# Weight casts of a recurrent layer with a gated feed-forward: four gate slots, casts in halves and in another order, down and output weights kept from the first tile

## The diff under test

The gate/up slices get a fourth slot; the room comes from two scratch buffers, whose uses move into `sb_x5` and `sb_scr`. A ring matrix and a group of down weights are cast by two transfers each instead of one. The output weights (ring 6, 7) and all down weights are cast in tile 0 only and kept there; r and k are cast last in tile 1, v in tile 2, g in tile 3. The casts of tile 0 are issued in another order, with the first half of the down weights among the gate/up slices and the output weights behind them. The third and fourth output tiles of 128 rows get buffers of their own, in `sb_ke` and `sb_k`, so that the stores of all four are issued at the end of the tile, and nothing inside a tile waits for a store; the exponentials into `sb_ke` and the key copies of the next tile wait for them. The statistics of tile 0's first normalisation move from ScalarE and VectorE to VectorE alone.

```diff
-NGU = 3
+NGU = 4
 RING = ["r", "k", "v0", "v1", "g0", "g1", "o0", "o1"]
 LAST_CAST_GU = [1 + (h + h // 3) % 3 for h in range(NHC)]
-LAST_CAST_RING = [1, 2, 3, 1, 2, 3, 1, 2]
-LAST_CAST_WD = [[1, 2, 3, 1], [2, 3, 1, 2]]
+LAST_CAST_RING = [1, 1, 2, 2, 3, 3, 0, 0]
+LAST_CAST_WD = [[0, 0, 0, 0], [0, 0, 0, 0]]
...
-    sb_xntB = A("sb_xntB", [128, D], BF16)
-    sb_junk = A("sb_junk", [128, D], BF16)
...
-    xnt = [dT_f[:, 3072:4096], sb_xntB[:]]
+    xnt = [dT_f[:, 3072:4096], sb_x5[:].rearrange("p s t -> p (s t)")]
...
+    res = res + [b[:].rearrange("p h t -> p (h t)").bitcast(F32)
+                 for b in (sb_ke, sb_k)]
...
+    junk = sb_scr[:].rearrange("p s t -> p (s t)")
...
-                e.wait_ge(d_out[t % 2], 16 * (2 * it + 1))
-            e.dma_start(res[t % 2], x_d[s, ts, :]).then_inc(d_res[t % 2], 16)
+                e.wait_ge(t_mt, 4 * (it + 1))
+            e.dma_start(res[t], x_d[s, ts, :]).then_inc(d_res[t], 16)
 
         def store_out(it, t):
             s, ts = tok(it, t)
             e.wait_ge(v_out, 4 * it + t + 1)
-            e.dma_start(out_d[s, ts, :], res[t % 2]).then_inc(d_out[t % 2], 16)
+            e.dma_start(out_d[s, ts, :], res[t]).then_inc(d_out[t], 16)
...
-            keep_gu(it, 3)
-            keep_gu(it, 4)
+            if it == 0:
+                for hc in range(4):
+                    keep_gu(0, hc)
+            for hc in range(4, 10):
+                keep_gu(it, hc)
             keep_ring(it, 2)
-            keep_gu(it, 5)
             keep_ring(it, 3)
-            for g in range(4):
-                keep_gu(it, 6 + g)
-                keep_wd(it, 0, g)
-            for hc in range(10, 14):
+            for hc in range(10, 16):
                 keep_gu(it, hc)
             keep_ring(it, 4)
-            for hc in range(14, 18):
+            for hc in range(16, 19):
                 keep_gu(it, hc)
             keep_ring(it, 5)
-            for hc in range(18, 22):
+            for hc in range(19, 22):
                 keep_gu(it, hc)
-            keep_ring(it, 6)
-            keep_ring(it, 7)
             if nxt:
                 load_x(it + 1, 0)
                 load_x(it + 1, 1)
             keep_gu(it, 22)
             keep_gu(it, 23)
+            for g in range(4):
+                keep_wd(it, 0, g)
             load_res(it, 0)
             load_res(it, 1)
             if nxt:
                 load_x(it + 1, 2)
                 load_x(it + 1, 3)
+            keep_ring(it, 6)
+            keep_ring(it, 7)
+            if nxt:
+                for hc in range(4):
+                    keep_gu(it + 1, hc)
+                keep_ring(it + 1, 0)
+                keep_ring(it + 1, 1)
             for g in range(4):
                 keep_wd(it, 1, g)
-            store_out(it, 0)
             load_res(it, 2)
-            store_out(it, 1)
             load_res(it, 3)
-            for hc in range(3):
-                keep_gu(it + 1, hc)
-            keep_ring(it + 1, 0)
-            keep_ring(it + 1, 1)
-            store_out(it, 2)
-            store_out(it, 3)
-        e.wait_ge(d_out[0], 16 * 2 * N_MT)
-        e.wait_ge(d_out[1], 16 * 2 * N_MT)
+            for t in range(NST):
+                store_out(it, t)
+        for t in range(NST):
+            e.wait_ge(d_out[t], 16 * N_MT)
...
+        def cast_ring(it, j, p):
             if it > LAST_CAST_RING[j]:
                 return
...
+            if p:
+                e.dma_start(sb_ring[:, sl, 4:8], ring_src[j][:, 4:8],
+                            max_dma_last_dim=8192).then_inc(d_ring[sl], 16)
+                return
...
+            e.dma_start(sb_ring[:, sl, 0:4], ring_src[j][:, 0:4],
+                        max_dma_last_dim=8192).then_inc(d_ring[sl], 16)
...
+        def cast_wd(it, half, g, p):
             if it > LAST_CAST_WD[half][g]:
+                return
...
         cast_gu(0, 0)
+        ln_rstd(0, 0)
         e.dma_start(sb_wx0[:], wdr["w_x0"]).then_inc(d_x0w, 16)
+        ln_rstd(0, 1)
         cast_gu(0, 1)
-        ln_rstd(0, 0)
-        ln_rstd(0, 1)
+        ln_rstd(0, 2)
         e.dma_start(sb_wx2[:], wdr["w_x2"]).then_inc(d_x2w, 16)
-        ln_rstd(0, 2)
         ln_rstd(0, 3)
         e.dma_start(sb_ww1[:], wdr["w_w1"]).then_inc(d_x2w, 16)
         cast_gu(0, 2)
         cast_gu(0, 3)
+        cast_ring(0, 0, 0)
         cast_gu(0, 4)
+        cast_ring(0, 0, 1)
         cast_gu(0, 5)
         cast_gu(0, 6)
-        cast_ring(0, 0)
-        cast_gu(0, 7)
-        cast_gu(0, 8)
+        cast_ring(0, 1, 0)
         e.dma_start(sb_ww2[:], wdr["w_w2"]).then_inc(d_w2c, 16)
         e.dma_start(sb_u[:], wdr["w_u"]).then_inc(d_w2c, 16)
         e.dma_start(sb_smask[:], wdr["c_smask"]).then_inc(d_w2c, 16)
+        cast_gu(0, 7)
+        cast_ring(0, 1, 1)
+        cast_gu(0, 8)
         cast_gu(0, 9)
-        cast_ring(0, 1)
+        cast_ring(0, 2, 0)
         cast_gu(0, 10)
+        cast_ring(0, 2, 1)
         cast_gu(0, 11)
-        cast_ring(0, 2)
+        cast_ring(0, 3, 0)
         cast_gu(0, 12)
-        cast_ring(0, 3)
+        cast_gu(0, 13)
+        cast_ring(0, 3, 1)
         e.dma_start(sb_gnw[:], wdr["w_gnw"]).then_inc(d_gn, 16)
         e.dma_start(sb_gnb[:], wdr["w_gnb"]).then_inc(d_gn, 16)
+        cast_ring(0, 4, 0)
+        cast_gu(0, 14)
+        cast_ring(0, 4, 1)
+        cast_wd(0, 0, 0, 0)
+        cast_gu(0, 15)
+        cast_gu(0, 16)
+        cast_wd(0, 0, 0, 1)
+        cast_gu(0, 17)
+        cast_wd(0, 0, 1, 0)
+        cast_gu(0, 18)
+        cast_ring(0, 5, 0)
+        cast_wd(0, 0, 1, 1)
+        cast_gu(0, 19)
+        cast_ring(0, 5, 1)
+        cast_wd(0, 0, 2, 0)
+        cast_gu(0, 20)
+        cast_gu(0, 21)
+        cast_wd(0, 0, 2, 1)
+        cast_gu(0, 22)
+        cast_wd(0, 0, 3, 0)
+        cast_gu(0, 23)
+        cast_wd(0, 0, 3, 1)
         for it in range(N_MT):
             nxt = it + 1 < N_MT
             if it:
-                cast_gu(it, 3)
                 cast_gu(it, 4)
-                cast_ring(it, 2)
                 cast_gu(it, 5)
-                cast_ring(it, 3)
-                for g in range(4):
-                    cast_gu(it, 6 + g)
-                    cast_wd(it, 0, g)
-                for hc in range(10, 13):
+                cast_ring(it, 2, 0)
+                cast_gu(it, 6)
+                cast_ring(it, 2, 1)
+                cast_gu(it, 7)
+                cast_ring(it, 3, 0)
+                cast_gu(it, 8)
+                cast_ring(it, 3, 1)
+                for hc in range(9, 14):
                     cast_gu(it, hc)
-            cast_gu(it, 13)
-            cast_ring(it, 4)
-            for hc in range(14, 18):
-                cast_gu(it, hc)
-            cast_ring(it, 5)
-            cast_gu(it, 18)
-            cast_gu(it, 19)
-            if it == 0:
-                cast_wd(0, 0, 0)
-                cast_wd(0, 0, 1)
-            cast_gu(it, 20)
-            cast_gu(it, 21)
-            cast_ring(it, 6)
-            cast_ring(it, 7)
-            cast_gu(it, 22)
-            cast_gu(it, 23)
-            if it == 0:
-                cast_wd(0, 0, 2)
-                cast_wd(0, 0, 3)
+                cast_ring(it, 4, 0)
+                cast_gu(it, 14)
+                cast_ring(it, 4, 1)
+                for hc in range(15, 18):
+                    cast_gu(it, hc)
+                cast_ring(it, 5, 0)
+                cast_gu(it, 18)
+                cast_ring(it, 5, 1)
+                for hc in range(19, 24):
+                    cast_gu(it, hc)
+            else:
+                for j in (6, 7):
+                    cast_ring(0, j, 0)
+                    cast_ring(0, j, 1)
+                    cast_gu(1, j - 6)
             if nxt:
                 ln_rstd(it + 1, 0)
-                for hc in range(3):
+                for hc in range(0 if it else 2, 4):
                     cast_gu(it + 1, hc)
-                cast_ring(it + 1, 0)
-                cast_ring(it + 1, 1)
+                for j in (0, 1):
+                    cast_ring(it + 1, j, 0)
+                    cast_ring(it + 1, j, 1)
             for t in range(NST):
                 if nxt and t < 3:
                     ln_rstd(it + 1, t + 1)
                 gn_rstd(it, t)
                 if t == 1:
                     for g in range(4):
-                        cast_wd(it, 1, g)
+                        cast_wd(it, 1, g, 0)
+                        cast_wd(it, 1, g, 1)
...
-                e.wait_ge(d_x[j] if j < 2 else d_xp[j - 2], 16)
-                src = x_first[j]
-            else:
-                e.wait_ge(d_x[j % 2], 16 * (n // 2))
-                src = x_ln[j % 2]
-            if it:
-                e.wait_ge(p_ln, n - 3)
-            e.drain()
-            e.activation(out=sb_junk[:], in_=src, func=AF.Copy,
+            src = x_ln[j % 2]
+            e.wait_ge(d_x[j % 2], 16 * (n // 2))
+            e.wait_ge(p_ln, n - 3)
+            e.wait_ge(v_h, NHC * it)
...
+                e.wait_ge(d_out[2], 16 * it)
...
+            if it:
```

(95 more changed lines are left out.)

## The computation

```python
def reference(x, ...):                    # x: [16, 2048, 1024] float32
    xn = layernorm(x)
    s = attn(xn, ...)                     # rwkv6: chunks of 32, 4 heads, DK 128, DV 256
    g = silu(ffn(xn, w_gate, w_up, w_down))
    return x + s * g

def attn(x, ...):
    delta = shifted(x) - x                # the row before, minus this one
    x5 = tanh((x + delta * x0_mu) @ x0_w.T).reshape(B, L, 5, 32)
    mix = einsum('blnr,hnr->blnh', x5, x2_w) + x_bias      # five mixes: r, w, k, v, g
    r = (x + delta * r_mu) @ r_w.T                         # 512 wide
    w = tanh((x + delta * w_mu) @ w_w1.T) @ w_w2.T + w_b2
    k = (x + delta * k_mu) @ k_w.T                         # 512 wide
    v = (x + delta * v_mu) @ v_w.T                         # 1024 wide
    g = (x + delta * g_mu) @ g_w.T                         # 1024 wide
    o = chunk_rwkv6(r, k, v, -exp(w), bonus)
    return (groupnorm(o) * gn_w + gn_b) * silu(g) @ o_w.T

def ffn(x, ...):                          # hidden 3072; int32 weights times 1/127
    return (silu(x @ w_gate.T) * (x @ w_up.T)) @ w_down.T
```

## The kernel as it stood

| | |
|---|---|
| TensorE busy | 1752.8 us, 93% |
| VectorE, ScalarE, GpSimd busy | 58%, 26%, 9% |
| software queue (casts) | 81.70 MB written, 26.6% of 16 engines' span |
| sync engine's and ScalarE's hardware queues | q1: 77.69 MB, 11.7%; q10: 138.16 MB, 21.2% |

### One profiled run, no edit

How to read it: one execution, slowest core, us unless ns; L and a number is a source line. 1 busy time by engine, 2 the same in 40 slices (tenths; PEclk the granted TensorE clock), 3 DMA queues, 4 the chain that set the end, 5 groups by cost and what they waited for, 6 DMA issues and landing times.

```text
span 1888.5 us, 26669 instructions; the slowest of 8 cores (1871.5 to 1888.5 us)
## 1 busy us (share of the span) xinstructions
PE 1752.8 (93%) x9248; PEld 802.9 (43%) x9248; DVE 1092.3 (58%) x1881; ACT 482.1 (26%) x810; POOL 169.7 (9%) x350
## 2 busy tenths in 40 slices
PE   4978988698898998989999999999999999999997
PEld 2333443243443444434444444544454444544453
DVE  4445564264754566544666565764757465764845
ACT  1123311032211242112421143211431143211411
POOL 2210201011200002000020000100010000100000
PEclk9988989799998999989999999999999999999999
DMA  6989649987749875587554435364444525364322
GB/s 126 154 149 184 135 96 200 180 167 158 172 144 208 195 195 158 163 213 196 174 168 160 164 114 199 101 234 134 156 155 158 176 95 215 107 223 137 120 67 91
DMA packets 73361, 299.26 MB, mean 158 GB/s; under 512 B 8015, under 2 KB 8464, under 8 KB 66960
## 3 DMA queue, kind: packets, MB, share of 16 engines
q0 software_dynamic: 24128, 81.70, 26.6%
q10 hardware_dynamic: 29088, 138.16, 21.2%
q1 hardware_dynamic: 20016, 77.69, 11.7%
HBM read 335.19 MB, written 44.04 MB: 201 GB/s over the span
## 4 chain that ended last, share of the span: by engine, by line
PE 79%; DMA 14%; DVE 2%; issue 2%; ACT 1%; DVEq 1%; POOL 0%; ACTq 0%; SPq 0%; POOLq 0%
PE PB L1137 15%; PE PB L1142 15%; PE PB L1267 8%; PE PB L1256 7%; DMA sb_gu<-w_gu 7%; PE PB L1429 6%; PE PB L1405 6%; PE PB L1295 6%; DMA sb_wd<-w_fd 3%; PE PB L1365 3%; PE PB L1348 3%; PE PB L1165 3%; DMA out<-sb_xin 1%; DMA sb_wd<-kept_wd 1%; DMA sb_gu<-kept_gu 1%
## 5 line engine op out<-in xcount | busy, mean ns | idle before, releaser
L1137 PE MATMUL PB<-sb_xnT,sb_gu 128*128 128x512 bf16 x1536 | 384.6, 396 | 50.5 <-DMA sb_gu<-w_gu 46.2
L1142 PE MATMUL PB<-sb_xnT,sb_gu 128*128 128x512 bf16 x1536 | 370.5, 385 | 0.0
L782 DVE SCALAR_TENSOR_TENSOR sb_hall<-PB,sb_scr 128x512 bf16<-128x512 f32 x192 | 131.5, 689 | 388.4 <-ACT sb_scr L631 388.1
L631 ACT ACTIVATE sb_scr<-PB 128x512 bf16<-128x512 f32 x192 | 113.8, 597 | 666.4 <-PE PB L1142 666.3
L1137 PEld LDWEIGHTS PB<-sb_xnT,sb_gu 128*128 128x128 bf16 x1536 | 145.2, 100 | 259.0 <-issue 114.6
L1142 PEld LDWEIGHTS PB<-sb_xnT,sb_gu 128*128 128x128 bf16 x1536 | 152.9, 100 | 190.6 <-issue 16.8
L850 DVE SCALAR_TENSOR_TENSOR sb_xin<-PB,sb_xb,sb_dT 128x512 bf16<-128x512 f32 x320 | 217.4, 743 | 21.9 <-DMA out<-sb_xin 21.9
L1256 PE MATMUL PB<-sb_wd,sb_hall 128*128 128x512 bf16 x768 | 182.2, 387 | 20.8 <-DMA sb_wd<-w_fd 20.8
L1267 PE MATMUL PB<-sb_wd,sb_hall 128*128 128x512 bf16 x768 | 181.3, 385 | 7.1 <-DMA sb_wd<-w_fd 6.1
L1295 PE MATMUL PB<-sb_ring,sb_ogT 128*128 128x512 bf16 x512 | 117.5, 383 | 3.7 <-ACT sb_ogT L655 3.3
L640 ACT ACTIVATE sb_wc<-PB 128x512 bf16<-128x512 f32 x64 | 38.2, 597 | 317.3 <-PE PB L1267 317.3
(11 more groups left out here) (139 smaller groups left out, 1728.4 us busy)
## 6 DMA issues: line engine op xcount, KB each, us to landing
sb_gu<-kept_gu ACTq DMA_DIRECT2D x120, 512.0 KB, 4.0
sb_ring<-kept_ring ACTq DMA_DIRECT2D x41, 1024.0 KB, 6.4
sb_gu<-w_gu POOLq DMA_DIRECT2D x72, 512.0 KB, 8.7
sb_xin<-x SPq DMA_DIRECT2D x64, 512.0 KB, 6.2
sb_wd<-kept_wd ACTq DMA_DIRECT2D x41, 768.0 KB, 6.5
sb_wd<-w_fd POOLq DMA_DIRECT2D x23, 768.0 KB, 15.8
out<-sb_xin SPq DMA_DIRECT2D x32, 512.0 KB, 4.0
kept_gu<-sb_gu SPq DMA_DIRECT2D x24, 512.0 KB, 7.3
```

What stands on the lines that cost most here:

```text
L631: e.activation(out=sb_scr[:, p, :], in_=GB[p][:], func=AF.Silu, bias=0.0, scale=INV127).then_inc(a_silu, 1)
L782: e.scalar_tensor_tensor(out=sb_hall[:, hc, :], in0=UB[p][:], scalar=INV127, in1=sb_scr[:, p, :], op0=ALU.mult, op1=ALU.mult).then_inc(v_h, 1)
L1137: e.matmul(GB[p][:], sb_gu[:, sl, 0, c, :], sb_xnT[:, c, :], start=(c == 0), stop=(c == NC - 1))
L1142: i = e.matmul(UB[p][:], sb_gu[:, sl, 1, c, :], sb_xnT[:, c, :], start=(c == 0), stop=(c == NC - 1))
```

## Timing with the edit

Run time went down by 3.9%.

The changed kernel takes 1826.39 us (median; 1814.15 to 1865.88) beside 1893.13 us; the ratio is 0.961 (95% interval 0.954 to 0.968). Forecast were 1826 us and a range of 1798 to 1862. The profiled execution took 1834.1 us, on its slowest core, core 5, 1832.5; cores 4 to 7 span 1818.7 to 1832.5 us there, cores 0 to 3 1803.2 to 1814.7 us.

The account below looks back on a forecast made before the run. The prediction took weight casts to bound the first four tiles (135.9 us of excess) and TensorE the steady ones. Its terms gave 1893.9 - 50 - 20 = 1824 us, stated as 1826, range 1798 to 1862.

Parts of the forecast that it names:

- Casts out of tiles 1 to 3: Three intervals after tile 1's r projection: fewer casts and shorter waits cut 65.0 us of excess to about 15, gaining 50.
- 20 us at the start of tile 1: First interval, 70.9 us over a steady tile: its late part, at the start of tile 1, should give 20 us.
- nothing in tile 0: Tile 0 stays bound by its casts, its DMA share already 0.91 to 0.95, so no gain there.
- The strongest way to the other side: Tile 0: ten kept copies (8.4 MB, 24 us) and output casts delay down casts; end near 1900 us; chance of slower 0.05.
- Four output buffers: Tiles 1 to 3: four buffers end the mix's wait for output stores, their part of 16.4 us.
- Steady tiles keep their 213.7 us: Later tiles, bound by TensorE: the interval between r projections stays 213.7 us, no gain or loss.
- The sum: Whole kernel: 1893.9 - 50 - 20 = 1824 us, stated as 1826.

## Looking back

### Why the prediction was right

**The main cause.** The kernel is 3.9% faster because tiles 1 to 3 cast less: all down weights and the output weights are cast in tile 0 only. Taken alone, that new table of last casts made the kernel before 1.9% faster; taken out of the changed kernel it left 1.2% of the 3.9%. The other part came from the fourth gate/up slot (another 1.2 points on top of the table, 0.9 points lost when it alone was taken away) and from the order in which casts and stores are issued (about one point: the kernel before with table and slot reached a ratio of 0.970, the changed kernel with casts in whole transfers 0.956). In tile 1 no part does it alone: with the table alone TensorE waited 38.2 us there for gate/up casts, with the old table but slot and order 29.4 us, with table and slot in the old order 10.1 us, with all three 2.3 us. Which piece of the order matters, that of the casts or that of the stores on the sync queue, was not taken apart.

**Casts out of tiles 1 to 3, 65 us of excess to about 15, a gain of 50.** Right in mechanism and size: the three intervals after tile 1's r projection fell from 706.0 to 653.5 us on the slowest core, 52.5 us, and by 54.4 us by the medians of eight cores. The comparison that it rested on, that tile 1 would then cast about as much as tile 2 did, which hardly waited for gate/up casts, holds only with the slot and the order; the table alone gave 28.0 us there (37.0 by the medians). The clock followed: in tile 1's gate/up part it had been 0.88 and is 0.98 and then 1.00.

**20 us at the start of tile 1, and nothing in tile 0.** It was 14.6 us on the slowest core and 12.1 by the medians, somewhat less than said, and the place was wrong. From tile 0's r projection to the second half of its g projection the time fell from 118.5 to 104.6 us; from there to tile 1's r projection it stayed, 166.1 and 165.4. Tile 0 casts the same bytes in both, but their order lets them arrive when they are needed: gate/up waits before 300 us fell from 20.7 to 7.4 us. The old table with slot and order kept this gain (tile 1's r projection at 343.1 us), the table alone had none of it (366.4 us). It is the order more than the slot: by the medians of eight cores this part of tile 0 took 118.0 us before, 118.8 with table and slot in the old order, 107.8 in the new order with three slots and 104.2 with four.

**The strongest way to the other side, down casts of tile 0 held back by the output casts and the copies' stores.** It happened, in part. Waits for down casts in tile 0 rose from 7.7 to 29.2 us, one of them 18.5 us. In the same stretch, from tile 0's g projection to tile 1's r, gate/up waits fell from 17.0 to 2.3 us, so that the stretch kept its length and the start of tile 1 gave nothing. In the changed kernel, from 187 to 262 us, queue (packets, MB, share of 16 engines) and issues (engine, count, KB each, median us to landing):

```profile
q0 software_dynamic: 2230, 7.03, 60.3%
q1 hardware_dynamic: 1817, 9.72, 39.3%
...
kept_ring<-sb_ring SPq DMA_DIRECT2D x4, 1024.0 KB, 17.9
sb_wd<-w_fd POOLq DMA_DIRECT2D x8, 384.0 KB, 30.3
kept_wd<-sb_wd SPq DMA_DIRECT2D x4, 768.0 KB, 8.1
```

The 16 DMA engines are full; stores of copies, residual loads and the like on the sync queue have 39.3% of them, where in the same part of tile 0 before they had 11.4%, and a cast of 384 KB takes 30.3 us to land, where 768 KB had taken 14.3. Before, these casts were also issued when the queues had run empty (no packet from 227.0 to 233.5 us); here earlier casts, those of the k weights among them, were still under way. The Trainium skill, "DMA: Bandwidth & Descriptors", section "Queues, rings and completion order", says that each engine goes round the queues that have work, a packet at a time. The trace agrees with that so far as both queues moved data in every 10 us of this stretch; no run here shows the turns. The granted clock of the stretch is 0.73, between the levels of 1.2 and 2.4 GHz, and 0.50 in the 18.8 us in which TensorE did next to nothing; the down matmuls before that wait took 379 ns, those behind it up to 634.

How much of this goes with the stores can be read from the changed kernel with the old table put back: its tile 0 casts the same weights in the same order, output casts included, but stores no copy of down or output weights. Waits for down casts in its tile 0 were 13.4 us, and a cast of 384 KB landed after 18.4 us (median from 177 to 262 us) beside 18.7% for the sync queue. So the greater part of the rise goes with the stores, although the stretch was no shorter there (166.1 us by the medians, 163.3 in the changed kernel): gate/up waits took their place. With the table alone, where the output casts still stand ahead of the last gate/up slices, the waits were 15.7 us.

**Four output buffers, 16 us of waits for mixes that wait for the output stores.** The waits went, but mostly without the buffers. With two buffers and all else changed, TensorE waited 8.3 us for mixes on the slowest core, and the kernel was not slower (1818.92 us, 0.959). With the table alone, VectorE's wait for the stores was 9.4 us instead of 21.9. What the buffers gave, the steady tiles lost again, as the next point shows.

**Steady tiles keep their 213.7 us.** Almost. On cores 0 to 3 a steady tile takes 214.2 to 215.1 us, where before it took 213.7 to 214.6, and the time from tile 4's r projection to the end grew by 2.6 us. On the slowest core tiles take 215 to 219 us and the end grew by 15.6 us, but cores 4, 5 and 7 of this one execution carry nearly all of that. The DMA engines of cores 4 to 7 were busy for 0.62 to 0.65 of the time from 600 to 999 us, those of cores 0 to 3 for 0.57 to 0.58, at the same 177 to 178 GB/s; why is open. What the change itself cost is read from the medians of eight cores: the end takes 818.8 to 819.8 us in the four kernels that have two residual buffers, and 821.1 to 823.8 us in the four that have four. TensorE then waits longer for the kept down weights, as here on the slowest core from 1109 to 1150 us, where residual rows three and four are loaded into `sb_ke` and `sb_k`:

```profile
sb_wd<-kept_wd ACTq DMA_DIRECT2D x4, 768.0 KB, 7.8
...
sb_ke<-x SPq DMA_DIRECT2D x1, 512.0 KB, 8.7
sb_k<-x SPq DMA_DIRECT2D x1, 512.0 KB, 9.5
```

The last of the four lands after 11.3 us; on cores 0 to 3 it lands after 7.9 to 9.4 us in this tile. Before, in the same part of a steady tile, the two loads of residual rows came later, and the last landed after 7.5 us on the slowest core. With two buffers, where the loads again wait for the stores, the waits for kept down weights after 999 us were 0.7 to 5.1 us on the eight cores instead of 3.8 to 12.5, and 1.0 to 5.1 instead of 3.8 to 6.3 on cores 0 to 3. So the runs bear out that the earlier loads cost some us in the steady tiles; later loads into four buffers were not tried.

**The sum.** On the slowest cores it was 4.5 + 14.6 + 52.5 - 15.6 = 56.0 us against a forecast of 70. By the means of cores 0 to 3 it was 3.1 + 13.4 + 58.7 - 2.6 = 72.6: an earlier start of tile 0 that was not foreseen, less than 20 us up to tile 1, more than 50 behind it, and a small loss in the steady tiles. The measured ratio of 0.961 is 74 us of 1893.13. So the total came out near the forecast by more than luck, since its largest term was right in place and size; that the smaller errors nearly cancel is luck.

### What to carry to other kernels

When several tiles pay for the same preparation, lay out by tile how many bytes the slow path must move and how much room it has; moving work into the tile that is already full can still pay if three others run clear, but the price shows there as one long wait. A stream of casts wants less work, room and the right order together: here the table alone, or slot and order without it, left tile 1 waiting 18 us or more on every core, and all of them together at most 3.8. A buffer that removes a wait also moves a transfer to an earlier time, so look at what that transfer will then meet.

### What the runs showed of the hardware

- Beside the sync queue's stores and loads, at 39.3% of the DMA engines, and behind earlier casts, a cast of half a down group took 30.3 us to land (median); beside 18.7%, in the same order of casts, 18.4 us; before, a whole group beside 11.4%, issued into an empty queue, took 14.3 us.
- Two plain loads of 512 KB beside four of 768 KB: the last of the four landed after 11.3 us on the slowest core and after 7.9 to 9.4 us on cores 0 to 3; without the two, 7.5 us.
- While TensorE waited 18.5 us for a cast, its granted clock fell to 0.50, the lower of its two levels, and the down matmuls behind the wait took up to 634 ns instead of 379.
- Cutting casts of 1 MB and 768 KB in halves made no measurable difference: 0.956 whole, 0.961 in halves, with overlapping intervals.
